# Two attention heads of a pair share one set of PSUM accumulators

### What is the reference?

```python
def attention(x, w_in, w_gate, b_gate, amplitudes, sharpness, offsets):   # H = 16, HD = 8
    k, v, q = heads(split(x @ w_in))
    scores = einsum('bhqd,bhkd->bhqk', q, k) / sqrt(HD) + tisa_bias(amplitudes, sharpness, offsets)
    out = einsum('bhqk,bhkd->bhqd', softmax(scores), v)
    a, g = split(out @ w_gate + b_gate)
    return a * sigmoid(g)

x = x + attention(layernorm(x), ...)
x = x + ffn_fp8(layernorm(x), weight, bias)
```

### What does the change do?

The value tiles of the two heads of a pair put their 8 value columns and their column of ones in different places (columns 0 to 8 and 16 to 24 of 32), and the matmuls of both heads add into the same accumulators: the first group of the first head starts them, the last group of the second head ends them. The accumulators are copied out once per pair. Both heads' denominators are then sent, inverted by one instruction, stored and spread, one GpSimd multiply normalises both heads, and both are stored. At the end, both heads of the last pair are turned, normalised and turned back, with 64 rows in `last_rows` instead of 32. (Blank lines of the diff are left out.)

```diff
@@ -111,10 +112,11 @@
         t128 = [sb(f"t128_{p}", [P, 2 * S], F32) for p in range(2)]
         vst = [sb(f"vst{p}", [P, NT, VW], F32) for p in range(2)]
         pbuf = sb("pbuf", [P, 8, S], F32)
-        dc = [sb(f"dc{p}", [P, B * S // P], F32) for p in range(2)]
+        dcs = sb("dcs", [P, 2, B * S // P], F32)
+        dc = [dcs[:, p, :] for p in range(2)]
         rd = sb("rd", [P, S], F32)
         o_sbs = sb("o_sbs", [P, 2, S], F32)
-        o_sb = [o_sbs[:, p, :] for p in range(2)]
+        o_sb = o_sbs[:, 0, :]
         big = pbuf[:, :, :].rearrange("p a c -> p (a c)")
...
@@ -276,7 +278,7 @@
         def copy_v(eng, h, p):
-            eng.tensor_copy(vst[p][:, :, 0:HD], v_all[:, :, :].rearrange("p n (h d) -> p h n d", d=HD)[:, h])\
+            eng.tensor_copy(vst[p][:, :, ROW2 * p:ROW2 * p + HD], v_all[:, :, :].rearrange("p n (h d) -> p h n d", d=HD)[:, h])\
                .then_inc(vst_in, 1)
         x_t = io["x"].rearrange("b (n p) d -> p (b n) d", p=P)
@@ -291,7 +293,7 @@
         def value_fills(p):
-            return [(vst[p][:, :, :], 0.0), (vst[p][:, :, HD:HD + 1], 1.0)]
+            return [(vst[p][:, :, :], 0.0), (vst[p][:, :, ROW2 * p + HD:ROW2 * p + HD + 1], 1.0)]
         later_fills = minus_rows(1) + value_fills(1) + [(rd[:, :], 1.0)]
         LATER = len(later_fills)
...
@@ -770,9 +771,9 @@
         num_in = [sem(f"num_in{b}") for b in range(B)]
         GPH = TB
-        def copy_half(eng, p, c):
-            src, dst = ps[:, 6 + c, :], o_sb[p][:, S - 1 - c * HALF:(S - 1 - (c + 1) * HALF if c == 0 else None):-1]
+        def copy_half(eng, c):
+            src, dst = ps[:, 6 + c, :], o_sb[:, S - 1 - c * HALF:(S - 1 - (c + 1) * HALF if c == 0 else None):-1]
             if c == 0:
                 return eng.tensor_copy(dst, src)
             return eng.activation(dst, src, ACT.Copy)
@@ -801,16 +802,19 @@
         num = [num_all[:, cols(b)] for b in range(B)]
         EARLY = (H - 2) * HD
-        def send_denominators(eng, p):
-            eng.dma_start(dc[p][:, :], o_sb[p][HD:P:32, :]).then_inc(den_in[p], 16)
-        def spread_inverses(eng, p):
-            for b in range(B):
-                r = r_dram[p, b]
-                eng.dma_start(rd[32 * b:32 * b + HD, :],
-                              bass.AP(tensor=r.tensor, offset=r.offset, ap=[[0, HD], [1, S]])).then_inc(rd_in, 16)
+        def send_denominators(eng):
+            for p in range(2):
+                eng.dma_start(dc[p], o_sb[ROW2 * p + HD:P:32, :]).then_inc(den_in, 16)
+        def spread_inverses(eng):
+            for p in range(2):
+                for b in range(B):
+                    r = r_dram[p, b]
+                    r0 = 32 * b + ROW2 * p
+                    eng.dma_start(rd[r0:r0 + HD, :],
+                                  bass.AP(tensor=r.tensor, offset=r.offset, ap=[[0, HD], [1, S]])).then_inc(rd_in, 16)
         with nc.Block() as block:
             @block.sync
@@ -823,20 +827,22 @@
                     load_qk(eng, h, p, head_in[p])
                     load_maxima(eng, h, p, head_in[p])
-                def normalise_and_store(h, p, before):
-                    h = in_range(h)
-                    settled(eng, inv_ready[p], before + 1)
-                    eng.dma_start(r_dram[p].rearrange("b (j c) -> (b j) c", c=B * S // P), dc[p][:, :])\
-                       .then_inc(inv_out[p], 16)
-                    settled(eng, inv_out[p], before * 16 + 16)
-                    spread_inverses(eng, p)
-                    settled(eng, o_norm, h + 1)
-                    for b in range(B):
-                        eng.dma_start(o_dram[b][h],
-                                      o_sb[p][32 * b:32 * b + HD, :]).then_inc(o_stored[p], 16)
+                def normalise_and_store(pair, before):
+                    settled(eng, inv_ready, before + 1)
+                    for p in range(2):
+                        eng.dma_start(r_dram[p].rearrange("b (j c) -> (b j) c", c=B * S // P), dc[p])\
+                           .then_inc(inv_out, 16)
+                    settled(eng, inv_out, before * 32 + 32)
+                    spread_inverses(eng)
+                    settled(eng, o_norm, before + 1)
+                    for p in range(2):
+                        h = in_range(pair * 2 + p)
+                        for b in range(B):
+                            r0 = 32 * b + ROW2 * p
+                            eng.dma_start(o_dram[b][h], o_sb[r0:r0 + HD, :]).then_inc(o_stored, 16)
                 eng.wait_ge(first_in, 16 * 16)
@@ -849,36 +855,26 @@
                     settled(eng, groups_done, i * (2 * GPH) + SETS)
                     with eng.If(i > 0):
-                        settled(eng, o_ready[0], i * 2 + 1)
-                        settled(eng, o_ready[1], i * 2 + 1)
-                        send_denominators(eng, 1)
+                        settled(eng, o_ready[0], i + 1)
+                        settled(eng, o_ready[1], i + 1)
+                        send_denominators(eng)
                     load(i * 2 + 1, 1)
                     with eng.If(i > 0):
-                        normalise_and_store(i * 2 - 1, 1, i - 1)
+                        normalise_and_store(i - 1, i - 1)
                     settled(eng, groups_done, i * (2 * GPH) + (GPH + SETS))
-                    settled(eng, o_ready[0], i * 2 + 2)
-                    settled(eng, o_ready[1], i * 2 + 2)
-                    send_denominators(eng, 0)
                     with eng.If(i < NH2 - 1):
                         load(i * 2 + 2, 0)
                     with eng.If(i > NH2 - 2):
                         eng.wait_ge(vst_in, H)
-                        eng.wait_ge(o_stored[0], 16 * B * NH2)
-                        eng.wait_ge(o_stored[1], 16 * B * NH2)
+                        eng.wait_ge(o_stored, 16 * 2 * B * NH2)
                         for b in range(B):
                             eng.dma_start(num[b][0:EARLY, :], o_dram[b, 0:H - 2]).then_inc(num_in[b], 16)
-                    normalise_and_store(i * 2, 0, i)
                 eng.wait_ge(bg_ready, 1)
                 eng.dma_start(bg_dram.rearrange("(o a) c -> o a c", o=1), bg_parts[:, :, :]).then_inc(bg_out, 16)
                 eng.wait_ge(bg_out, 16)
                 eng.dma_start(bg_rows[:, :], bg_dram).then_inc(bg_out, 16)
-                eng.wait_ge(o_stored[0], 16 * B * (NH2 + 1))
-                for b in range(B):
-                    eng.dma_start(num[b][EARLY:EARLY + HD, :], o_dram[b, H - 2]).then_inc(num_in[b], 16)
             @block.gpsimd
             def _(eng):
@@ -897,13 +893,10 @@
                     with eng.If(i > 0):
                         settled(eng, rd_in, i * (2 * 16 * B))
-                        eng.tensor_tensor(o_sb[1], o_sb[1], rd[:, :], ALU.mult).then_inc(o_norm, 1)
+                        eng.tensor_tensor(o_sb, o_sb, rd[:, :], ALU.mult).then_inc(o_norm, 1)
                     settled(eng, groups_done, i * (2 * GPH) + (GPH + SETS))
                     with eng.If(i < NH2 - 1):
                         copy_v(eng, in_range(i * 2 + 2), 0)
-                    settled(eng, rd_in, i * (2 * 16 * B) + 16 * B)
-                    eng.tensor_tensor(o_sb[0], o_sb[0], rd[:, :], ALU.mult).then_inc(o_norm, 1)
             @block.tensor
             def _(eng):
@@ -947,16 +940,16 @@
                         eng.wait_ge(p_ready, i * (8 * GPH) + 4 * (g + 1))
                         if t == 0:
                             eng.wait_ge(vst_in, i * 2 + (p + 1))
-                    if t == 0:
-                        eng.wait_ge(o_ready[c], i * 2 + (p + 1))
+                    if t == 0 and p == 0:
+                        eng.wait_ge(o_ready[c], i + 1)
                     for b in range(B):
                         last = eng.matmul(ps[32 * b:32 * b + 32, 6 + c, :], vst[p][:, b * TB + t, :],
                                           slot(g, b)[:, c * HALF:(c + 1) * HALF],
-                                          start=(t == 0), stop=(t == TB - 1))
+                                          start=(t == 0 and p == 0), stop=(t == TB - 1 and p == 1))
                     if c == 1:
                         last.then_inc(groups_done, 1)
-                    elif t == TB - 1:
+                    elif t == TB - 1 and p == 1:
                         last.then_inc(half_done, 1)
                 for g in range(LAG):
@@ -998,33 +991,24 @@
                             if b == 0 and g == LAG - 1:
                                 with eng.If(i > 0):
-                                    eng.wait_ge(half_done, i * 2)
-                                    eng.wait_ge(o_stored[1], i * (16 * B))
-                                    copy_half(eng, 1, 0).then_inc(o_ready[0], 1)
-                            if b == 0 and g == GPH + LAG - 1:
-                                eng.wait_ge(half_done, i * 2 + 1)
-                                eng.wait_ge(o_stored[0], i * (16 * B) + 16 * B)
-                                copy_half(eng, 0, 0).then_inc(o_ready[0], 1)
```

(72 more changed lines are left out.)

### Where does the old version spend its time?

The page is one execution under the profiler, slowest core; times in us unless marked ns, Lnnn a source line. Parts: engine busy times, 40 slices in busy tenths (PEclk is TensorE's granted clock), DMA queues, the critical chain, the costliest instruction groups (busy, mean ns, idle before and its releaser), DMA issues.

```text
span 614.1 us, 12743 instructions
## 1 busy us (share of the span) xinstructions
PE 573.1 (93%) x4022; PEld 156.0 (25%) x4022; DVE 551.1 (90%) x687; ACT 552.4 (90%) x615; POOL 91.0 (15%) x93
## 2 busy tenths in 40 slices
PE   8980999999999999999999999999999999999945
PEld 3640122222222222222222222222222222225532
DVE  8960899999999999999999999999999999984885
ACT  5860999999999999999999999999999999983475
POOL 5361200101010101010101010101010101012630
PEclk9996799999999999999999999999999999999968
DMA  7344603141424141414141414141414141400004
GB/s 181 138 101 142 192 21 109 54 121 48 121 47 125 43 123 45 128 41 125 43 134 40 124 40 133 36 131 39 134 35 129 39 136 35 129 11 18 1 0 138
DMA packets 29483, 52.63 MB, mean 86 GB/s; under 512 B 9437, under 2 KB 20698, under 8 KB 28506
## 3 DMA queue, kind: packets, MB, share of 16 engines
q1 hardware_dynamic: 27560, 51.83, 30.3%
q10 hardware_dynamic: 1906, 0.60, 0.4%
HBM read 42.35 MB, written 9.16 MB: 84 GB/s over the span
## 4 chain that ended last, share of the span: by engine, by line
ACT 43%; issue 37%; PE 9%; DMA 4%; DVE 3%; SPq 2%; ACTq 1%; DVEq 0%
ACT pbuf L1037 18%; ACT split L1037 17%; ACT pbuf L1045 3%; PE ps L1239 3%; ACT split L1045 2%; DMA gl_scratch<-gvl 2%; SPq L302 1%; DMA amp<-in_L_attn_amplitudes 1%; PE ps L578 1%; PE ps L586 1%; PE ps L1234 1%; PE ps L954 1%; PE ps L929 1%; ACT o_sbs L778 1%; ACTq L1036 1%
## 5 line engine op out<-in xcount | busy, mean ns | idle before, releaser
L988 DVE TENSOR_TENSOR pbuf<-ps,t 128x1024 f32<-128x1024 f32 x192 | 230.1, 1217 | 18.4 <-PE ps L929 14.4
L988 DVE TENSOR_TENSOR split<-ps,t 128x1024 f32<-128x1024 f32 x192 | 231.8, 1223 | 13.4 <-PE ps L929 8.0
L1037 ACT ACTIVATE pbuf<-pbuf 128x1024 f32<-128x1024 f32 x192 | 207.8, 1270 | 14.8 <-DVE pbuf L988 14.6
L1037 ACT ACTIVATE split<-split 128x1024 f32<-128x1024 f32 x192 | 203.2, 1279 | 0.9 <-DVE split L988 0.9
L929 PE MATMUL ps<-qb,kb 33*128 33x512 f16 x1024 | 184.0, 390 | 20.3 <-SPq L843 13.3
L954 PE MATMUL ps<-pbuf,vst 128*32 128x512 f32 x1024 | 137.0, 607 | 0.0
L954 PE MATMUL ps<-split,vst 128*32 128x512 f32 x1024 | 136.0, 604 | 1.0 <-ACT split L1045 1.0
L929 PEld LDWEIGHTS ps<-qb,kb 33*128 33x128 f16 x1024 | 48.6, 93 | 307.0 <-DVE pbuf L988 113.9
L938 PE MATMUL ps<-t64s,ident 128*64 128x512 f16 x512 | 80.5, 395 | 0.0
L1045 ACT ACTIVATE split<-ps 128x1024 f32<-128x1024 f32 x64 | 79.2, 1238 | 0.0
L1045 ACT ACTIVATE pbuf<-ps 128x1024 f32<-128x1024 f32 x64 | 78.9, 1233 | 0.0
(11 more groups left out here) (150 smaller groups left out, 321.4 us busy)
## 6 DMA issues: line engine op xcount, KB each, us to landing
t<-g_scratch SPq DMA_DIRECT2D x16, 960.0 KB
kb<-k_scratch SPq DMA_DIRECT2D x120, 64.0 KB
t64s<-gh_scratch SPq DMA_DIRECT2D x16, 248.0 KB
t64s<-gl_scratch SPq DMA_DIRECT2D x16, 248.0 KB
qb<-q_scratch SPq DMA_DIRECT2D x60, 64.0 KB
x_sb<-in_L_attn_x SPq DMA_DIRECT2D x4, 512.0 KB, 7.7
q_scratch<-split SPq DMA_DIRECT2D x8, 256.0 KB, 2.8
k_scratch<-split SPq DMA_DIRECT2D x8, 256.0 KB, 3.0
```

The lines of the kernel that those rows point to most:

```text
L988: eng.tensor_tensor(slot(g, b), banks(unit(k), 2), t128[p][:, t * P:t * P + S], ALU.add).then_inc(z_ready, 1)
L1037: eng.activation(buf, buf, ACT.Exp).then_inc(p_ready, 1)
```

### How fast was the old version?

| | |
|---|---|
| time, median of 3 (lowest to highest) | 617.87 us (616.51 to 618.18) |
| profiled execution: its own time, its span | 615.97 us, 614.1 us |
| granted TensorE clock, mean | 0.971 |
| PE busy (matmuls) | 573.1 us, 93% |
| DVE busy | 551.1 us, 90% |
| ACT busy | 552.4 us, 90% |
| POOL busy | 91.0 us, 15% |
| DVE bias additions, L988 | 384 of 1.22 us each |
| ACT exponentials, L1037 and L1045 | 512 of 1.23 to 1.28 us each |
| ACT copies of accumulators, L778 | 16 of 0.81 us each |
| GpSimd multiplies, L900 and L906 | 15 of 2.39 us each |

### What was predicted before the run?

The prediction took a loop of TensorE, VectorE and ScalarE with almost no slack as the bound: 617.9 - 3.8 (copies) + 0.5 (end) = 614.6 us, range 613.2 to 616.2 us.

### Did it help?

The edit hardly moved the run time (-0.38%).

| | before | after |
|---|---|---|
| time, median of 20 executions each, in turns | 617.4 us | 614.5 us |
| ratio after to before, 95% interval | | 0.9962 [0.995, 0.9974] |
| profiled execution: its own time, its span | 615.97 us, 614.1 us | 613.8 us, 612.0 us |

This one says that it saves 2.3 us, between 1.6 and 3.1 us; the distance of the two medians is 2.9 us. The time came out as forecast (614.6 us), the gain smaller than forecast (3.3 us) by either measure.

The account below looks back on a forecast made before the run.

Parts of the forecast that it names:

- What gave the gain: In the saturated loop, eight of sixteen copies of each accumulator half go, each saving 0.47 us: 3.8 us less.
- Which copy: At a head's end ScalarE copies one accumulator half (0.79 us), VectorE the other; the step takes 0.47 us more.
- The chain of sending and normalising: Denominators, inverses, stores and halved GpSimd multiplies, now once per pair, should stay hidden, having about 61 us.
- The end: After the loop, longer normalisation and reciprocal, and twice the rows from last_rows to v_all, together cost +0.5 us.
- the 0.47 us belonged to the change of head and not to the copies: Rival, at head ends: the change of head itself costs the 0.47 us; time 618.4 us; within 0.3% given 0.12.
- VectorE would only shift the loss into the steps behind: Rival, in the loop: nearly full VectorE moves the loss to later steps; time 618.4 us; within 0.3% given 0.12.

### Why was the prediction right about the time and too high about the gain?

A step is one group of four score tiles (one tile of 128 keys for each of the four sequences); it takes 3.75 us in the loop. A step is timed from one exponential of the fourth sequence, which ScalarE reads out of PSUM, to the next.

**What gave the gain: held, and shown.** The prediction said that the copies of the accumulators at a head's end make one step of the nearly full loop 0.47 us longer each time, and that eight of sixteen go: 3.8 us. In the trace after, the eight steps in the middles of the pairs take 29.95 us instead of 33.77 us, 3.82 us less, and TensorE's stall behind ScalarE's activation is there 7 times instead of 15. With only the two copies and their waits put back in the middle of each pair, all else of the change kept, the eight steps took 33.76 us again and the kernel was 1.4 us slower than the one before the change. That is the main cause of the measured gain.

**Which copy: ScalarE's.** The prediction left this half open: it named both engines, and then the late activation. An extra copy of 0.73 us on ScalarE alone, for which nobody waits, made the eight steps 4.12 us longer; an extra instruction of 0.68 us on VectorE alone made them 1.24 us longer, and the loop behind its first head 0.61 us. Taking ScalarE's copy alone away wasn't tried. Over the whole kernel both engines were busy 90% of the span, but in the loop they were not alike. The kernel before from 90 to 540 us (columns: stretch, us, PE busy, PEld, DVE, ACT, POOL, granted clock, DMA share, GB/s):

```profile
...
90.00:540.00 450.00, 445.04 (x3308) 98.93 (x3306) 434.54 (x386) 450.00 (x488) 39.90 (x29) 1.00 0.31 85
...
```

ScalarE was busy all of the 450 us, VectorE 434.5 us. Behind the extra instruction VectorE's bias additions started 1.13 us apart at first, instead of 1.25 us, so part of it was made good (that this is why so little was left is read from the timelines, not tested by itself). The chain is: copy on ScalarE, the exponential that reads PSUM late, TensorE without its banks for the next scores of the fourth sequence, for 0.34 us. TensorE has next to no slack in the loop (from 90 to 540 us it was busy 445.0 us before and 447.6 us after), so the stall isn't made good.

**The chain of sending and normalising: held.** The denominators, inverses, multiplications and stores of two heads together were expected to stay hidden, and did. GpSimd's busy time fell from 91.0 to 72.4 us, and with the copies alone put back the loop behind the first head was as long as before the change (453.25 and 453.34 us), so that doing this chain half as often gave at most 0.1 us.

**The end: this step failed in size.** The prediction took +0.5 us for the longer normalisation, the longer reciprocal and twice the rows from `last_rows` to `v_all` together. Measured from the last exponential to the first gate product: 11.56 instead of 10.23 us, +1.33 us. The two VectorE instructions, the reciprocal with 0.56 instead of 0.36 us and the multiplication with 0.69 instead of 0.42 us, took +0.47 us together, which uses up the whole +0.5 us. The transfer alone took 0.84 us more from its issue to its landing (3.64 instead of 2.80 us), and nothing was left for it. With 8 of 16 rows in each of the four transfers the first gate product began 2.74 us after the issue instead of 3.78 us, so the amount carried is what costs. The Trainium skill, "DMA: Bandwidth & Descriptors", section "Anatomy of one DMA", gives a fit of about 2.0 us plus the bytes at 436 GB/s for transfers issued from GpSimd; by it 32 KB more would cost an estimated 0.08 us. These transfers are issued from SyncE and ScalarE, two on each queue, and 32 KB more in each cost ten times that; the measurement decides.

**The sum.** -3.8 + 1.3 us is -2.5 us; the first 65 us and the loop's second step added 0.4 us in the profiled execution, where the clock came back a little later (from 68 to 71 us the mean granted clock was 0.59, in the profile before 0.73). That fits the span (-2.1 us) and the timed ratio, 0.9962 [0.995, 0.9974], or -2.3 us. The forecast gain of 3.3 us was too high by the 0.8 us of the transfer. That the time itself was met to 0.1 us was partly luck: the forecast began at 617.9 us, and the kernel before took 617.4 us in the larger comparison. The rest comes from the scatter: the executions of the changed kernel lay between 613.4 and 618.1 us, and their median is 2.9 us under that of the kernel before, where the ratio says 2.3 us.

**The rivals of the prediction.** That the 0.47 us belonged to the change of head and not to the copies is refuted by the middle of the pair: the head still changes there and the step takes 3.74 us. That VectorE would only shift the loss into the steps behind is refuted too: all other steps of the loop together took 0.20 us more than before, and the second step of all, at the clock's return, has 0.30 us more by itself.

### What carries over to other kernels?

Where several engines are nearly full in one loop, compare the step with the extra work against its neighbours and look at which engine TensorE stands idle for: an instruction of nearly the same length lengthened its step by 0.5 us on one engine and by 0.15 us on the other, with the same 90% busy over the whole kernel. The busy time in the loop alone already differed, 450.0 and 434.5 of 450 us. When work moves from the middle to the end, price each link of the chain at the end by itself, the transfer too: its size had to be counted although it carries only 64 KB. Where repetitions of one kernel differ by more than the effect, the length of a stretch that the disturbance doesn't reach (here the loop behind its first head, which two profiles of one kernel gave alike within 0.03 us) tells what the total time cannot.

### What did the runs show of the hardware that was not expected?

The moment at which TensorE's full clock came back differed between executions of the same kernel, and with it the length of the first head by 1.8 us. The busy times and the granted clock of the changed kernel in two stretches of 3 us (columns: stretch, us, PE busy, PEld, DVE, ACT, POOL, granted clock, DMA share, GB/s), first profile:

```profile
...
71.00:74.00 3.00, 3.00 (x26) 0.51 (x18) 2.91 (x3) 1.76 (x3) 0.00 (x0) 1.00 0.66 149
74.00:77.00 3.00, 3.00 (x28) 0.76 (x28) 2.90 (x4) 3.00 (x4) 0.00 (x0) 1.00 0.50 82
```

The second profile of the same kernel:

```profile
...
71.00:74.00 3.00, 3.00 (x14) 0.34 (x12) 1.49 (x2) 1.52 (x2) 0.00 (x0) 0.50 0.57 132
74.00:77.00 3.00, 3.00 (x22) 0.69 (x24) 2.49 (x3) 2.00 (x3) 0.00 (x0) 0.87 0.50 97
```

TensorE did next to nothing from 50 to 60 us (busy 0.13 us in the first profile), and the granted clock was 0.50, that is 1.2 GHz; from 60 us on it worked again. In one execution it had the full 2.4 GHz before 71 us, in the other only after 74 us, and the first head took 31.66 and 33.43 us. The Trainium skill, "TensorE: Matmul & The Clock Gate", section "What's actually happening", says that the clock follows how busy the array has been of late and that the moment of the change differs from run to run, by 500 ns either way. These traces agree that it differs, but by more: the two moments lie over 3 us apart, and the measurement decides.

Of four transfers from SBUF to SBUF under way together on two queues, the one waited for took 3.64 us with 64 KB in each and 2.80 us with 32 KB in each, 0.84 us less.

VectorE's bias additions of 128x1024 (1.21 to 1.22 us long each) start 1.25 us apart in the steady loop, and 1.13 us apart when VectorE is late behind an extra instruction of 0.68 us.
